# Cross-attention and feed-forward: scores with keys on partitions, softmax maxima by transposed reductions, whole-bank exponentials

### Which function is being tuned?

```python
# x, ctx: 16 sequences x 128 tokens x 1024; 32 query heads, 8 key/value heads of 32; G = 4 query heads per key head
Q = layernorm(x) @ Wq + bq;  K = ctx @ Wk + bk;  V = ctx @ Wv + bv
scores = einsum('bhgqd,bhkd->bhgqk', Q, K) / sqrt(32)
y = einsum('bhgqk,bhkd->bhgqd', softmax(scores, axis=-1), V)
x = x + y @ Wo + bo
n = layernorm(x)                      # last 205 columns of n times -4
x = x + scale * (n @ ffn_kernel)      # ffn_kernel is 0/1, 1024 x 1024
```

### What does the change do?

The attention is cut into 8 units of 2 key heads; a unit's scores have the 128 keys on partitions and 4 query heads x 128 queries along a bank, one bank for each key head, in plain float32 from undivided keys and queries. The maximum of a query is taken in steps: a VectorE reduction that transposes 32x32 blocks, a TensorE transpose, a second reduction, a multiplication by a mask, and a TensorE matmul with ones that adds the negative maximum onto the scores in their banks. One ScalarE instruction takes the exponentials of 2 banks. They are used as they are, as the moving operand of the value matmul and of a matmul with ones that gives the sums; the product is scaled afterwards. Groups are ordered by half of the heads, then sequence. The first chunk of keys and values is multiplied in plain float32 from the loaded tile, and is loaded first. Weights are cut by pairs of query heads; the constants come in one load; x is kept for the residual. All lists of steps are new.

```diff
-N_WARM = 24
+N_WARM = 12
-GROUPS = tuple((b, j) for j in range(J) for b in range(NB))
+GROUPS = ((0, 0), (0, 1), (1, 0), (1, 1))
+N_UNIT = 2 * len(GROUPS)
...
-    ("x", 0), ("raw", 0), ("raw", 1), ("raw", 2), ("raw", 3), ("raw", 4), ("x", 1), ("raw", 5), ("raw", 6),
...
+    ("kvx", 0), ("kvx", 1), ("x", 0), ("kvx", 2), ("kvx", 3), ("x", 1), ("kvx", 4), ("kvx", 5), ("kvx", 6),
+    ("kvx", 7), ("const",), ("wq", 0, 0, 0), ("wq", 0, 0, 1), ("wq", 0, 1, 0), ("wq", 0, 1, 1), ("wq", 1, 0, 0),
...
+    S = nc.alloc_psum_tensor("S", [P, 4, HALF], F32)
+    YS = [nc.alloc_psum_tensor(f"YS{i}", [P, HALF], F32) for i in range(2)]
+    QB = [nc.alloc_psum_tensor(f"QB{i}", [P, HALF], F32) for i in range(2)]
...
+            def exp(n):
+                act.wait_ge(shifted, nth(PE_STEPS, "sb", n))
+                if n >= N_PT:
+                    act.wait_ge(attended, nth(PE_STEPS, "att", (n - N_PT) // 2))
+                u0, u1 = heads(n)
+                act.activation(pt[n % N_PT][:, :, :], S[:, u0:u1 + 1, :], ACT.Exp).then_inc(exp_done, 1)
...
+            def tred(n):
+                dve.wait_ge(scored, nth(PE_STEPS, "sa", n))
+                if n < 2:
+                    dve.wait_ge(pm_zeroed, n + 1)
+                u0, u1 = heads(n)
+                dve.tensor_reduce(pm[n % 2][:, u0:u1 + 1, 0:HALF // HD],
+                                  S[:, u0:u1 + 1, :].rearrange("p u (i q) -> p u i q", q=HD),
+                                  AX, ALU.max, apply_transpose=True).then_inc(group_max, 1)
...
+            def mred(n):
+                dve.wait_ge(max_turned, nth(PE_STEPS, "pmt", n))
+                dve.tensor_reduce(mx[n % 2][:, :], YS[1][:, 0:P].rearrange("p (i q) -> p q i", q=HD),
+                                  AX, ALU.max, negate=True).then_inc(max_ready, 1)
...
+            def spread_max(n):
+                dve.wait_ge(max_ready, nth(DVE_STEPS, "mred", n))
+                if n < 2:
+                    dve.wait_ge(const_loaded, 16)
+                dve.tensor_tensor(bd[n % 2][:, :, :],
+                                  const_s[:, C_MASK:C_MASK + HALF // HD].unsqueeze(2).broadcast_to([P, HALF // HD, HD]),
+                                  mx[n % 2][:, :].unsqueeze(1).broadcast_to([P, HALF // HD, HD]),
+                                  ALU.mult).then_inc(spread, 1)
...
+            def stred(grp):
+                dve.wait_ge(summed, nth(PE_STEPS, "att", grp))
+                dve.tensor_reduce(sc[:, :], YS[1][:, :].rearrange("p (i q) -> p i q", q=HD),
+                                  AX, ALU.max, apply_transpose=True).then_inc(sum_col, 1)
...
+            def sbc(grp):
+                dve.wait_ge(sum_inv, nth(DVE_STEPS, "recip", grp))
+                dve.transpose(rb[:, :, :].rearrange("p i q -> p (i q)"),
+                              rc[:, :].unsqueeze(2).broadcast_to([P, HALF // HD, HD])).then_inc(inv_row, 1)
...
+            def ymul(grp):
+                dve.wait_ge(attended, nth(PE_STEPS, "att", grp))
+                dve.wait_ge(inv_row, nth(DVE_STEPS, "sbc", grp))
+                if grp >= 1:
+                    wait_ylo(dve, grp - 1)
+                dve.tensor_tensor(yt[:, :, :].rearrange("p g q -> p (g q)"), YS[0][:, :],
+                                  rb[:, :, :].rearrange("p i q -> p (i q)"), ALU.mult).then_inc(y_scaled, 1)
...
+            def kv(k):
+                if k == 0:
+                    pe.wait_ge(kvx_loaded[0], 16)
+                    terms = ((HI, HI),)
+                else:
+                    wait_lo(pe, "kvx", k)
+                    terms = TERMS
+                def chunk(p, cols):
+                    return kvx_raw[0][:, cols] if k == 0 else kvx_s[:, k - 1, p, cols]
                 for j in range(J):
+                    for w_part, c_part in terms:
+                        last = pe.matmul(S[:, j, 0:TOK], chunk(w_part, slice(TOK + j * P, TOK + (j + 1) * P)),
+                                         chunk(c_part, slice(0, TOK)),
+                                         start=k == 0, stop=k == KC - 1 and (w_part, c_part) == TERMS[-1])
                     if k == KC - 1:
                         last.then_inc(kv_done, 1)
                 for b in range(NB):
+                    for c_part, w_part in terms:
+                        last = pe.matmul(S[:, 2 + b, 0:KV], chunk(c_part, slice(b * P, (b + 1) * P)),
+                                         chunk(w_part, slice(TOK + KV, TOK + 2 * KV)),
+                                         start=k == 0, stop=k == KC - 1 and (c_part, w_part) == TERMS[-1])
                     if k == KC - 1:
                         last.then_inc(kv_done, 1)
...
-            def scores(n):
...
+            def sa(n):
...
+                for u in heads(n):
+                    rows = slice(u * HD, (u + 1) * HD)
+                    last = pe.matmul(S[:, u, :], kt[rows, j, b, :], qt[rows, j, b, :, :].rearrange("p g q -> p (g q)"),
+                                     start=True, stop=False, skip_group_check=True)
+                last.then_inc(scored, 1)
...
-            def transpose_p(n):
...
+            def pmt(n):
+                before = [s[1] for s in PE_STEPS[:PE_STEPS.index(("pmt", n))] if s[0] == "att"]
+                if before:
+                    pe.wait_ge(sum_col, nth(DVE_STEPS, "stred", before[-1]))
+                if n:
+                    pe.wait_ge(max_ready, nth(PE_STEPS, "pmt", n) - 1)
+                pe.wait_ge(group_max, nth(DVE_STEPS, "tred", n))
+                pe.transpose(YS[1][:, 0:P], pm[n % 2][:, :, :].rearrange("p u i -> p (u i)"),
+                             ident[:, :]).then_inc(max_turned, 1)
...
+            def sb(n):
+                pe.wait_ge(spread, nth(DVE_STEPS, "bd", n))
+                if n < 2:
+                    pe.wait_ge(ones_made, 1)
+                for u in heads(n):
+                    rows = slice(u * HD, (u + 1) * HD)
+                    last = pe.matmul(S[:, u, :], ones[rows, :], bd[n % 2][rows, :, :].rearrange("p i q -> p (i q)"),
+                                     start=False, stop=True, skip_group_check=True)
+                last.then_inc(shifted, 1)
...
+            def att(grp):
...
+                    last = pe.matmul(YS[1][u * HD:(u + 1) * HD, :], ones[:, 0:HD], pt[(2 * grp + u // 2) % N_PT][:, u % 2, :],
+                                     start=True, stop=True)
+                last.then_inc(summed, 1)
...
+                    last = pe.matmul(YS[0][u * HD:(u + 1) * HD, :], v_s[:, b, head * HD:(head + 1) * HD],
+                                     pt[(2 * grp + u // 2) % N_PT][:, u % 2, :], start=True, stop=True)
+                last.then_inc(attended, 1)
...
+    ("q", 1, 0, 0, 1), ("sa", 0), ("sa", 1), ("q", 1, 0, 1, 0), ("pmt", 0), ("q", 1, 0, 1, 1), ("pmt", 1), ("q",
+    1, 1, 0, 0), ("q", 1, 1, 0, 1), ("sb", 0), ("sb", 1), ("q", 1, 1, 1, 0), ("sa", 2), ("sa", 3), ("att", 0),
+    ("q", 1, 1, 1, 1), ("pmt", 2), ("pmt", 3), ("sb", 2), ("sb", 3), ("proj", 0, 1, 0), ("sa", 4), ("sa", 5),
+    ("att", 1), ("proj", 0, 1, 1), ("proj", 0, 0, 0), ("proj", 0, 1, 2), ("pmt", 4), ("proj", 0, 1, 3), ("proj",
...
-                pe.transpose(x_t[1][:, 0:P], ident[:, :], ident[:, :])
+                pe.matmul(YS[1][:, :], warm[:, 0:P], warm[:, :], start=True, stop=True)
```

More of the change, by code:

```diff
@@ L33 @@
 KVX = TOK + 2 * KV
-AHEAD = 3
-RAW = 6
-PR = 4
-KB = 1024
[L41 to L55, removed]
@@ L56 @@
-C_WQ1 = RAW_CHUNKS.index(("wq", 1, 0))
-C_WO = RAW_CHUNKS.index(("wo", 0))
-GROUPS = tuple((b, j) for j in range(J) for b in range(NB))
[L61 to L66, removed]
-N_WARM = 24
+HP = 2
+QC = 2 * P
+RAW = 5
+N_PT = 3
+N_WO_A = 5
+KB = 1024
+N_WARM = 12
+GROUPS = ((0, 0), (0, 1), (1, 0), (1, 1))
+N_UNIT = 2 * len(GROUPS)
+C_BQ, C_BK, C_SCALE, C_MASK, C_BV = 0, J * G, J * G + J, J * G + J + 1, J * G + J + 1 + HALF // HD
@@ L133 @@
[L133 to L137, removed]
@@ L153 @@
[L153 to L162, removed]
[6 rows of a table added]
+    ("att", 1), ("proj", 0, 1, 1), ("proj", 0, 0, 0), ("proj", 0, 1, 2), ("pmt", 4), ("proj", 0, 1, 3), ("proj",
+    0, 0, 1), ("pmt", 5), ("proj", 0, 0, 2), ("sb", 4), ("sb", 5), ("proj", 0, 0, 3), ("sa", 6), ("sa", 7),
+    ("att", 2), ("pmt", 6), ("pmt", 7), ("sb", 6), ("sb", 7), ("proj", 0, 0, 4), ("proj", 0, 1, 4), ("proj", 0,
@@ L163, in attention_ffn, with nth @@
+    ("ffn", 4, 7),
+)
+WEIGHTS = tuple(load for load in LOADS if load[0] in ("wq", "wo"))
+O_ORDER = tuple(step[1:3] for step in PE_STEPS if step[0] == "proj" and step[3] == KC - 1)
+def nth(table, *step):
+    return sum(s[0] == step[0] for s in table[:table.index(step) + 1])
+def attention_ffn(nc, kvx, x, consts, wq, wo, bo, ffn_w, out):
     base = (nc.sbuf_base + 31) // 32 * 32
     R_KVX = base
-    R_WQ0 = R_KVX + KC * 2 * KVX * 4
+    R_WQ0 = R_KVX + (KC - 1) * 2 * KVX * 4
     R_WQ1 = R_WQ0 + 32 * KB
@@ L180, in attention_ffn, with small @@
     cursor = [R_END]
-    def const(name, shape, dtype):
-        size = 4
+    def small(name, shape, dtype):
```

(273 more changed lines are left out.)

766 lines of the change are left out of this document (261 added, 505 removed), and 11 rows, old and new, of tables (ACT_STEPS, DVE_STEPS, PE_STEPS).

### Where does the old version spend its time?

The page is one execution under the profiler, slowest core; times in us unless marked ns, Lnnn a source line. Parts: engine busy times, 40 slices in busy tenths (PEclk is TensorE's granted clock), DMA queues, the critical chain, the costliest instruction groups (busy, mean ns, idle before and its releaser), DMA issues.

```text
span 121.0 us, 1914 instructions; the slowest of 8 cores (115.8 to 121.0 us)
## 1 busy us (share of the span) xinstructions
PE 107.2 (89%) x672; PEld 87.8 (73%) x672; DVE 80.2 (66%) x135; ACT 63.4 (52%) x187; POOL 56.1 (46%) x56
## 2 busy tenths in 40 slices
PE   4913799999999949999799849999999999999991
PEld 4913699999999848997778646895885767546461
DVE  0043575878999996989999985945225777634332
ACT  2103525879997929989899870999110103003000
POOL 7602046587745502496435949589920550030000
PEclk9995557999999999999999977999999999999999
DMA  2847999999868538006499880000000000000422
GB/s 61 183 94 249 346 327 338 326 287 282 291 157 291 191 119 326 5 0 249 139 395 262 203 317 0 3 0 0 5 0 0 0 3 5 0 0 0 173 87 87
DMA packets 6521, 17.56 MB, mean 145 GB/s; under 512 B 880, under 2 KB 1392, under 8 KB 6512
## 3 DMA queue, kind: packets, MB, share of 16 engines
q1 hardware_dynamic: 5040, 15.21, 38.5%
q0 software_dynamic: 1040, 2.10, 5.8%
q10 hardware_dynamic: 432, 0.14, 1.0%
HBM read 15.34 MB, written 1.05 MB: 135 GB/s over the span
## 4 chain that ended last, share of the span: by engine, by line
PE 50%; DVE 22%; issue 9%; DMA 9%; ACT 6%; SPq 1%; POOL 1%; DVEq 0%; POOLq 0%
PE bank L851 13%; PE bank L882 11%; DMA kvx_raw<-kvx 9%; DVE qy L613 5%; PE bank L723 4%; PE bank L755 4%; PE bank L817 4%; PE bank L734 3%; PE bank L804 3%; PE bank L797 3%; DVE xn L658 2%; DVE nb L619 2%; DVE wq_s L549 2%; DVE kpk L591 2%; PE bank L748 2%
## 5 line engine op out<-in xcount | busy, mean ns | idle before, releaser
L414 POOL TENSOR_TENSOR pr<-pr,rsum 128x512 f32<-128x512 f32 x16 | 17.6, 1103 | 17.9 <-DVE rsum L626 17.9
L755 PE MATMUL bank<-xt,wq_s 128*128 128x256 f32 x192 | 25.5, 285 | 0.0
L499 ACT ACTIVATE pr<-bank,nb 128x128 f32<-128x128 f32 x64 | 22.7, 393 | 3.5 <-DVE nb L619 3.5
L755 PEld LDWEIGHTS bank<-xt,wq_s 128*128 128x128 f32 x192 | 24.2, 191 | 0.4
L851 PE MATMUL bank<-wo_a,qy 128*128 128x512 f32 x72 | 19.2, 401 | 0.0
L851 PEld LDWEIGHTS bank<-wo_a,qy 128*128 128x128 f32 x72 | 12.8, 188 | 3.9 <-issue 1.7
L499 ACT ACTIVATION_READ_ACCUMULATOR pr<-bank,nb 128x1 f32 x64 | 14.9, 233 | 0.0
L882 PE MATMUL bank<-ffn_s,xnt 128*128 128x512 f16 (+2 forms) x80 | 14.4, 337 | 0.0
L723 PE MATMUL bank<-kvx_s 128*128 128x256 f32 x48 | 9.3, 339 | 5.0 <-DVE kvx_s L549 5.0
L463 ACT ACTIVATE kvx_s<-kvx_raw 128x768 fp32r<-128x768 f32 (+2 forms) x9 | 7.0, 772 | 12.8 <-DMA kvx_raw<-kvx 12.8
L723 PEld LDWEIGHTS bank<-kvx_s 128*128 128x128 f32 x48 | 7.9, 237 | 5.8 <-DVE kvx_s L549 5.8
(11 more groups left out here) (67 smaller groups left out, 179.8 us busy)
## 6 DMA issues: line engine op xcount, KB each, us to landing
raw<-wq SPq DMA_DIRECT2D x8, 512.0 KB, 14.1
raw<-wo SPq DMA_DIRECT2D x8, 512.0 KB, 5.3
kvx_raw<-kvx SPq DMA_DIRECT2D x7, 384.0 KB, 11.0
ffn_s<-ffn_w POOLq DMA_DIRECT2D x1, 2048.0 KB, 10.1
x_raw<-x SPq DMA_DIRECT2D x2, 512.0 KB, 8.6
x<-x SPq DMA_DIRECT2D x2, 512.0 KB, 5.8
out<-x SPq DMA_DIRECT2D x3, 256.0 KB, 2.1
bo_s<-bo SPq DMA_DIRECT2D x1, 512.0 KB, 4.7
```

Source lines behind the costliest of these rows:

```text
L414: pool.tensor_tensor(pr[n % PR][:, :, :], pr[n % PR][:, :, :], rsum[n % 2][:, :].unsqueeze(2).broadcast_to([P, U4, P]), ALU.mult).then_inc ...
L499: last = act.activation(pr[n % PR][:, u, :], score[n % AHEAD][:, u * P:(u + 1) * P], ACT.Exp, bias=nb[n % AHEAD][:, u:u + 1], accum_out=su ...
L755: last = pe.matmul(q_bank[j][g][:, 0:TOK], wq_s[j][:, k // 2, w_part, k % 2, g * P:(g + 1) * P], xt[:, k, x_part, :], start=k == 0 and (w_ ...
```

### How fast was the old version?

| what | value |
|---|---|
| time, median of 3 runs (122.92, 122.99, 124.46) | 122.99 us |
| span of the profiled execution, slowest core (the cores: 115.8 to 121.0) | 121.0 us |
| PE (TensorE matmuls) busy | 107.2 us, 89% |
| DVE (VectorE) busy | 80.2 us, 66% |
| ACT (ScalarE) busy | 63.4 us, 52% |
| POOL (GpSimd) busy | 56.1 us, 46% |
| granted PE clock, 10 to 20 us / 20 to 70 / 70 to 80 / 80 to 121 | 0.51 / 1.00 / 0.83 / 1.00 |
| share of DMA engines busy, 10 to 20 / 20 to 30 / 30 to 40 us | 0.99 / 0.99 / 0.80 |

### What happened to the run time?

The edit cost 3.4% of the run time.

| | before | after |
|---|---|---|
| time, median of 5 runs | 122.99 us (122.89 to 124.46) | 129.49 us (127.27 to 131.91) |
| ratio after / before, 95% interval | | 1.034 (1.024 to 1.045) |
| span of the profiled execution, slowest core | 121.0 us (core 7) | 127.7 us (core 5) |
| spans of the other cores | 115.8 to 120.9 us | 120.7 to 127.1 us |
| PE busy | 107.2 us | 112.0 us |

The changed kernel is slower by 3.4%. So core 3 (122.1 us, clock 0.958) is read beside the slowest, core 5 (127.7 us, 0.919).

What follows compares the result with a forecast made beforehand. The prediction took TensorE to bound the kernel where the change acts, the other engines having slack. From 122.99 us it took 3 for TensorE's work and 2 for the front, and added 0.5, giving 118.5 us, range 114 to 125.

Steps and rivals of the forecast that it cites:

- The front: Start of the kernel: first chunk loaded first and not split, so TensorE and the queries start earlier, 2 us gained.
- The work of TensorE: Attention: 27.5 us of TensorE work replaced by overlapping float32 strip matmuls and transposes; 8 us less on paper, 3 counted.
- The waits: TensorE's idle: 1.7 and 1.9 us behind the query parts go, a longer scores-to-exponentials chain adds; about even, some 4 us in all.
- The strongest way to the other side: Score and maxima matmuls: row strips do not overlap, about 142 us, or only pairs do, about 127; slower by over 2%: 0.21.

### Why was the prediction wrong?

The forecast was 118.5 us, faster by 4%; the change was slower by 3.4% (interval 2.4 to 4.5%), with a median of 129.49 us.

**The main cause.** TensorE, which bounds the kernel, now stands still seven to nine times in the attention, for 0.2 to 1.6 us each, mostly while VectorE takes the maxima from one link to the next, and its granted clock drops to the 1.2 GHz level behind these waits (on core 3 it is 0.50 from 59.7 to 66.0 us). On the slowest core of the profile, core 5, the idle between the first query matmul and the last matmul grew from 4.7 to 8.3 us and the loss by the clock from 1.8 to 10.1 us. With nothing changed but zeros multiplied in those waits, the clock stayed at 1.00 on all cores from the first query matmul on, and the ratio to the kernel before fell from 1.034 (1.024 to 1.045) to 0.996 (0.991 to 1.001). With the waits for the maxima taken away (zeros subtracted in their place) and all matmuls kept, it fell to 0.971 (0.963 to 0.979). The Trainium skill, "TensorE: Matmul & The Clock Gate", section "What's actually happening", says that "the default state is throttled, and activity releases the throttle"; the filled waits agree, with 1.00 where the same stretch had 0.66 and 0.71.

**The front: right in kind, too small.** It was said that the start gains 2 us, since the first chunk needs no split and is loaded first. The queries started 5.3 us earlier on the slowest core, and core by core 3.8 us earlier in the mean. The forecast left out that the clock from 10 to 20 us would rise, from 0.51 to 1.00; no run tells its share from that of the earlier start.

**The work of TensorE: the strips right, the saving wrong.** It was said that four matmuls on strips of 32 rows of the array (a quartet) run beside each other, and that TensorE would have 3 us less to do. Four did, in 1.14 us. The Trainium skill, "TensorE: Matmul & The Clock Gate", section "Measured speedup vs the span model", has four matmuls of 32 rows and 512 columns, packed in this way, 3.07 times as fast; this trace agrees that they overlap, a pair taking 1.13 us and four 1.14. But the subtraction of the maxima was counted as four quartets, and because its two tiles arrive one after the other it runs mostly as pairs, and takes 11.5 us as made, 8.5 with the waits filled and the clock held, against 4.6 where no maximum was waited for. TensorE's work from the first query matmul to the last matmul, counted as if at the full clock, came out 0.1 us (core 5) to 1.4 us (core 3) above that of the slowest core before, not 3 below. With the waits for the maxima taken away it was 81.5 us on a core at the full clock (87.1 less 5.6 of other waits), against 82.9 before, so somewhat less than half of the 3 us is there once the quartets hold.

**The waits: the step that failed.** It was said that the waits stay about even, TensorE standing for some 4 us in all. The two waits that were to go, of 1.7 and 1.9 us behind the query parts, did go; but with the new ones TensorE stood 6.0 us on core 3 and 8.3 on core 5, against 4.7 on the slowest core before. And no term of the sum was given to the clock, though the kernel before showed it at 0.83 between 70 and 80 us on its slowest core, behind an idle of 1.9 us. That row alone would not have given the size: the same idle stands on all eight cores of the kernel before, and on five of them the clock there stayed at 1.00. The missing term, 3.0 us more than before on core 3 and 8.3 more on core 5, is as large as the largest term of the sum (3 us of work), or larger.

**The strongest way to the other side** was that the strips do not overlap (127 or 142 us). The time came out near the first figure, but not that way: the strips overlapped, and the nearness is chance. That ScalarE, VectorE and GpSimd were relieved of 21, 6 and 13 us did not shorten TensorE's waits, which grew: VectorE has less to do in all, but each wait hangs on the length of one unit's chain, most of whose links it runs.

### What carries over to other kernels?

Count the links between two steps of the engine that bounds the kernel, not only the work on the others: a softmax with fewer instructions but a longer chain from scores to exponentials stalls TensorE if there is no independent matmul to put into each link (8.3 us of standing here on the slowest core, against 4.7). Where TensorE stands again and again, price the clock as well as the idle: here the loss by the half clock grew by more than the standing did (3.0 against 1.3 us on one core, 8.3 against 3.6 on another, both against the slowest core before), and zeros multiplied into the waits got 3.8% back without shortening the chain. Four matmuls on strips gain over two only if their operands are ready together: a pair took 1.13 us here, and four took 1.14.
